# Splitting row maxima on VectorE right behind a group's last maximum, and their transposing matmul at step 5 of a slot

## The chip, the cores and the metric

The kernel runs on one core of a Trainium2 chip. The metric is the device time of one execution in microseconds (us). The profile is one further execution, recorded by the hardware profiler; all rows below come from it. TensorE, VectorE, ScalarE and GpSimd appear as PE, DVE, ACT and POOL, the queue that issues the DMAs as SP.

## What is computed

x has the shape (4, 512, 256). Three stages follow each other, each on the layer-normalized x:

```python
x = x + 0.5 * ffn(_layernorm(x), ...)      # 704 hidden rows, silu(gate) * up, then down
x = x + attention(_layernorm(x), Wq, Wk, Wv, Wproj)
x = x + 0.5 * ffn(_layernorm(x), ...)
# in the attention: 16 query heads, 4 key/value heads, head size 16, rotary embedding
scores = jnp.einsum('bhqd,bhkd->bhqk', q, k) * scale
scores = jnp.where(causal, scores, jnp.finfo(scores.dtype).min)
attn = jax.nn.softmax(scores, axis=-1)
y = jnp.einsum('bhqk,bhkd->bhqd', attn, v)
```

## The kernel before

Each engine has its own program, in order, and they meet at semaphores. The change lies in the attention (123.8 to 346 us of the span).

**Groups and slots.** The 4 batch entries b have 4 key/value heads g each; one such pair is a group, with 4 query heads. In this document groups are numbered 4b+g, 0 to 15. The attention is a table of steps: `STEPS` gives every b four slots of 11 steps each, and slots are numbered in the same way, 0 to 19. Group n passes through five slots:

- slot n: `scores(i)` for the steps i = 0 to 10 on PE (L604, then a causal matmul L609), and on DVE the reduction of each unit to negated row maxima, `row_max(i)` (L919), into `mneg`. The scores' PSUM banks are a ring of four, shared with the `job`s (projections, transposes); PE may take a bank only when its reader four places back is done (`take_bank`).
- slot n+1: `split_max` writes the 16 maxima of each row as three bf16 parts into `mpart` (four dependent operations on 128x16 elements, each waiting on `m_step` for the one ahead). `maxima` on PE (L621) transposes them into `m_bank`. `copy_max` on ACT (L1111) copies them to `mT`. SP then issues the three DMAs of `max_rows` (L363), which put them beside the queries in `qst`.
- slot n+2: `shifted(i)`, i = 0 to 9, on PE (L633) computes the scores once more, transposed and with the maximum subtracted, and `exps(i)` on ACT (L1119) takes the exponential. `shifted(0)` waits for the landing of `max_rows`. `shifted(i)` waits for `exps(i-2)`, as there are two banks. POOL masks the result (L1285).
- slot n+3: `values` (L648) into `pv_bank`.
- slot n+4: `outputs` at step 2 transposes into `m_bank`, the bank that `maxima` also uses, and `heads_out` on DVE behind `row_max(3)` (L928, L932) divides. `maxima` waits for `y_done` of that `heads_out`.

**Beside this**, for the next b, the first slots of a b carry the queries and keys through a rotary embedding, one tile of three (pos) per slot 1, 2, 3 of each b: `swap` on SP exchanges the halves by two DMAs (L337). POOL runs `rope` at steps 0 to 2 of a slot (L1218, L1220, L1223). ACT rounds (`high_q`, L1013, step 4), POOL subtracts (`rest_q`, L1227, step 5), ACT rounds again (`middle_q`, L1017, step 6), and POOL subtracts again (`low_q`, L1231, step 7). The results go through DRAM and come back by `read_q` (L357), which the first scores of a group wait for.

**Orders that matter.** SP issues strictly in its written order: for example `max_rows(b, 1)`, then `swap` of tile 2, a write, `max_rows(b, 2)`, then `read_q(b+1, 0)`. ACT takes in one step first its jobs, then `high_q` or `middle_q`, then `exps`, then `copy_max`. In the kernel before, `split_max` stands on POOL at step 3 (`SPLIT_AT`), behind the three `rope` operations, and `maxima` and `copy_max` at step 6 (`MAXIMA_AT`), so `copy_max` is behind `middle_q` and `exps(6)`.

At a b's first slot DVE has the last projected result to add (L947), then four normalizations `xn` (L738, before and behind `row_max(0)`), and PE's transposes of `xn` (L561) wait for them.

Of the kernel before, what the change touches and what calls it, by code (L numbers as in the profile page):

```python
# [23 lines left out]
ALU = mybir.AluOpType  # L24
# [4 lines left out]
HEADS, KV, HD = 16, 4, 16  # L29
# [7 lines left out]
UNITS_S = 11  # L37
# [43 lines left out]
S_BANKS, P_BANKS = 4, 2  # L81
VALUES_AT = [3, 5, 7, 9]
OUTPUTS_AT, HEADS_AT = 2, 3
SPLIT_AT, MAXIMA_AT = 3, 6


SUMS_AT, STATS_AT, AGGR_AT, DEVIATION_AT = (1, 5), [(2, 0), (2, 2), (2, 4), (2, 6)], (2, 8), (3, 9)
# [30 lines left out]
def live(b, g):  # L118
    return 0 <= KV * b + g < KV * B


def present(kind, b):
    if kind == "s":
        return 0 <= b < B
    if kind == "x":
        return 0 <= b < B
    if kind in ("qkv", "v"):
        return 0 <= b + 1 < B
    return 0 <= b - 1 < B
# [7 lines left out]
def build(nc, x, wq, wk, wv, wproj, w_gate, s_gate, w_up, s_up, w_down, s_down, rope, out):  # L137
    with ExitStack() as ctx:
# [3 lines left out]
        def sem(name):  # L142
# [68 lines left out]
                    for at in (8, 12))  # L211
# [3 lines left out]
        mneg = sb("mneg", [P, 2, 4, NT])  # L215
        m_rest = sb("m_rest", [P, 4, NT])
        mpad = [sb(f"mpart{i}", [P, P], BF16) for i in range(2)]
        mpart = [m[:, 0:PARTS * HEADS].rearrange("p (part a j) -> p part a j", part=PARTS, a=4) for m in mpad]
# [25 lines left out]
        delta_done, x_done = sem("delta_done"), sem("x_done")  # L244
# [22 lines left out]
        GU_PARTS = [(first, k) for first in range(0, 2 * FULL + 1, 4) for k in range(KC)]  # L267
        C_DMAS = 5
        PRIMED = 1
        primed = dict(pe=[down_done, mT_ready, pv_done], dve=[h_done, x_done, yl_done, y_done],  # L270
                      act=[o_done, mT_done], pool=[hl_done, ml_done])
        PADS = 5

        def ring_bank(b, key):
# [430 lines left out]
        def _(dve):  # L705
# [204 lines left out]
            def attention():  # L910
                def row_max(b, g, i):
                    j, heads = score_units()[i]
                    at = KV * b + g
                    keys = P * (j + 1)
                    if i == 0:
                        dve.wait_ge(ml_done, PRIMED + max(at - 1, 0))
                    dve.wait_ge(s_ready, UNITS_S * at + i + 1)
                    acc = ring_bank(b, ("s", g, i))
                    dve.tensor_reduce(mneg[:, g % 2, heads[0]:heads[-1] + 1, j],  # L919
                                      acc[:, 0:keys * len(heads)].rearrange("p (a k) -> p a k", k=keys),  # L920
                                      AX.X, ALU.max, negate=True).then_inc(smax_done, 1)

                def heads_out(b, g):
                    at = KV * b + g
                    dve.wait_ge(oT_ready, at + 1)
                    dve.wait_ge(y_done, PRIMED + at)
                    o = m_bank[:, :].rearrange("p (j h d) -> p j h d", j=NT, h=4)
                    dve.reciprocal(rec[:, :], m_bank[:, HD:512:VW]).then_inc(rec_done, 1)  # L928
                    dve.wait_ge(rec_done, at + 1)
                    inv = rec[:, :].rearrange("p (j h a) -> p j h a", j=NT, a=1).to_broadcast([P, NT, 4, HD])  # L930
                    dst = ytok[:, :, 64 * g:64 * g + 64].rearrange("p j (h d) -> p j h d", h=4)
                    dve.tensor_tensor(dst, o[:, :, :, 0:HD], inv, ALU.mult).then_inc(y_done, 1)  # L932

                def read_job(b, key):
                    kind, at = key
                    if kind == "x":
                        dve.wait_ge(xh_done, KC * (b + B + 1) + at + 1)
                        dve.tensor_tensor(xl[:, at, :], ring_bank(b, key)[:, :], xh[:, at, :].bitcast(F32),
                                          ALU.subtract).then_inc(xl_done, 1)
                    elif kind == "y":  # L940
                        dve.wait_ge(yh_done, KC * (b - 1) + at + 1)
                        dve.tensor_tensor(yl[:, at, :], ring_bank(b, key)[:, :], yh[:, at, :].bitcast(F32),
                                          ALU.subtract).then_inc(yl_done, 1)
                    elif kind == "proj":
                        dve.wait_ge(proj_ready, 2 * (b - 1) + at + 1)
                        rows = X[:, tiles(b - 1, 2 * at, 2), :]
                        dve.tensor_tensor(rows, ring_bank(b, key)[:, :].rearrange("p (a c) -> p a c", a=2), rows,  # L947
                                          ALU.add).then_inc(x_done, 1)

                def iteration(b):  # L950
                    for slot, i in STEPS:
                        if present("x", b):
                            for t in range(NT):
                                if (slot, i) == NORMALIZE_AT[t]:
                                    normalize_tile(b + B + 1, (b + 1) % B, t)
                        if present("s", b):
                            row_max(b, slot, i)
                        key = JOBS.get((slot, i))
                        if key and present(key[0], b):
                            read_job(b, key)  # L960
                        if i == HEADS_AT and live(b, slot - 4):
                            heads_out(b - 1, slot)
                        if present("x", b + 1):
                            n, c = b + B + 2, (b + 2) % B
                            if (slot, i) == SUMS_AT:
                                row_sums(n, c)
                            if (slot, i) in STATS_AT:
                                tile_stats(c, STATS_AT.index((slot, i)))
                            if (slot, i) == AGGR_AT:
                                aggregate(n)  # L970

                for p in range(2):
                    add_down(0, B - 1, p)
                for b in range(B + 1):
                    iteration(b)
# [191 lines left out]
        def _(pool):  # L1167
# [109 lines left out]
            def attention():  # L1277
# [7 lines left out]
                    pool.affine_select(out=view, in_=view, compare_op=ALU.is_ge, fill=0.0, base=0,  # L1285
                                       pattern=[[0, count], [1, P]], channel_multiplier=-1).then_inc(sel_done, 1)

                def split_max(b, g):
                    at = KV * b + g
                    pool.wait_ge(smax_done, UNITS_S * (at + 1))  # L1290
                    if at >= 2:
                        pool.wait_ge(mT_ready, PRIMED + at - 1)
                    m, to = mneg[:, g % 2, :, :], mpart[g % 2]
                    pool.tensor_copy(to[:, 0, :, :], m).then_inc(m_step, 1)
                    pool.wait_ge(m_step, 3 * at + 1)
                    pool.tensor_tensor(m_rest[:, :, :], m, to[:, 0, :, :], ALU.subtract).then_inc(m_step, 1)
                    pool.wait_ge(m_step, 3 * at + 2)
                    pool.tensor_copy(to[:, 1, :, :], m_rest[:, :, :]).then_inc(m_step, 1)
                    pool.wait_ge(m_step, 3 * at + 3)
                    pool.tensor_tensor(to[:, 2, :, :], m_rest[:, :, :], to[:, 1, :, :], ALU.subtract).then_inc(ml_done, 1)  # L1300

                def take_values(b, g):
                    at = KV * b + g
                    if g == 0:
# [6 lines left out]
                def iteration(b):  # L1311
                    for slot, i in STEPS:
                        if i == 0 and live(b, slot - 1):
                            take_values(b + (slot - 1) // KV, (slot - 1) % KV)
                        if i == SPLIT_AT and live(b, slot - 1):
                            split_max(b + (slot - 1) // KV, (slot - 1) % KV)
                        if live(b, slot - 2):
                            at = KV * b + slot - 2
                            exps = UNITS_P * at
                            if i == 4:  # L1320
                                wait_exp(exps + 4)
                                mask(at, 0, 4, 0, 512)
                            if i == 8:
                                wait_exp(exps + 8)
                                mask(at, 4, 4, 0, 512)
                                mask(at, 4, 4, 384, 512)
                            if i == 10:
                                wait_exp(exps + 10)
                                mask(at, 8, 4, 0, 256)
                        if present("qkv", b):  # L1330
                            for pos in range(TILES):
                                if (slot, i) in ROPE_AT[pos]:
                                    rope(b + 1, pos, ROPE_AT[pos].index((slot, i)))
                                if (slot, i) == REST_AT[pos]:
                                    rest_q(b + 1, pos)
                                if (slot, i) == LOW_AT[pos]:
                                    low_q(b + 1, pos)
                        if (slot, i) == DEVIATION_AT and present("x", b + 1):
                            deviation(b + B + 2)
# [45 lines left out]
```

## Time and profile before

| | us |
|---|---|
| median of 3 runs | 447.12 (445.72 to 447.23) |
| the profiled execution | 448.97 |
| its span, first to last instruction | 447.3 |
| attention, b = 0 (slots 0 to 3) | 123.8 to 175.4 |
| b = 1 | 175.4 to 231.4 |
| b = 2 | 231.4 to 285.9 |
| b = 3 | 285.9 to 329.8 |
| slots 16 to 17 | 329.8 to 346.3 |

The profiled execution lies 1.85 us above the median. A row of a timeline gives the start, the duration, the engine, the line and operation, the tile written and those read, the shapes, a count, and in brackets how long the engine sat idle ahead of it and what released it. In the list of waits stand the total, the count and the longest.

### The profile page before, as it was taken

The numbers are of one execution on the slowest core, as the hardware profiler recorded it, in microseconds if no ns is written. First come the engines' busy times: TensorE is split into PE (matmuls) and PEld (weight loads), VectorE is DVE, ScalarE is ACT, GpSimd is POOL, SyncE is SP. The second block draws the span as 40 slices with busy tenths as digits, with TensorE's granted clock in tenths as the row PEclk, the third lists the DMA queues.
The fourth block names the chain that finished last, engine by engine and source line by source line (L and its number), as shares of the span: only waits on it lengthen the run. The fifth ranks groups of instructions, "written<-read, shape, count | busy, mean of one in ns | idle before, by whom it ended". The sixth has DMA issues, their size and how long they took to land. (4 is left out here: it accounts for less than half of the span.)

```text
span 447.3 us, 6874 instructions
## 1 busy us (share of the span) xinstructions
PE 366.2 (82%) x2394; PEld 249.4 (56%) x2409; DVE 280.4 (63%) x522; ACT 213.0 (48%) x379; POOL 211.7 (47%) x304
## 2 busy tenths in 40 slices
PE   1599699989576785998789887899997659899992
PEld 1588587867443432554355433644552548778782
DVE  4967298848578555586567765687740217687733
ACT  2445145436213544575546665366656204654441
POOL 2526254456816675186753786333333005363442
PEclk9999899989767767899999999899998869999997
DMA  8800000012651434015341143411000000001011
GB/s 246 253 1 1 3 2 0 12 37 64 195 153 24 131 95 142 20 45 165 97 142 56 27 145 96 144 36 38 3 3 1 0 3 0 22 28 47 0 47 47
DMA packets 24306, 28.76 MB, mean 64 GB/s; under 512 B 5073, under 2 KB 20433, under 8 KB 24273
## 3 DMA queue, kind: packets, MB, share of 16 engines
q1 hardware_dynamic: 24272, 28.33, 21.2%
q8 instruction: 20, 0.33, 0.3%
q14 instruction: 14, 0.11, 0.1%
HBM read 13.44 MB, written 11.53 MB: 56 GB/s over the span
## 5 line engine op out<-in xcount | busy, mean ns | idle before, releaser
L919 DVE TENSOR_REDUCE mneg<-bank 128x1 f32<-128x384 f32 (+3 forms) x176 | 108.2, 638 | 58.8 <-PE bank L609 54.6
L1119 ACT ACTIVATE pT<-bank 128x512 f32<-128x512 f32 x160 | 90.2, 593 | 58.2 <-PE bank L633 58.1
L1237 POOL TENSOR_TENSOR hl<-hf,hh 128x512 fp32r<-128x512 f32 (+1 forms) x48 | 62.3, 1303 | 100.6 <-ACT hh L1058 100.5
L414 PE MATMUL bank<-xh,guh 128*128 128x512 f32 x176 | 72.9, 414 | 7.4 <-issue 7.4
L633 PE MATMUL bank<-qst,kst 99*128 99x512 bf16 (+3 forms) x256 | 63.7, 315 | 17.3 <-DMA qst<-mT 12.4
L604 PE MATMUL bank<-kst,qst 96*128 96x128 bf16 (+3 forms) x256 | 67.3, 325 | 9.2 <-DMA qst<-expand 7.9
L1050 ACT ACTIVATE sg<-bank,s_gu 128x512 f32<-128x512 f32 (+1 forms) x48 | 33.0, 688 | 83.9 <-PE bank L416 75.0
L416 PE MATMUL bank<-xl,guh 128*128 128x512 f32 x176 | 71.8, 408 | 0.0
L1285 POOL TENSOR_SCALAR_AFFINE_SELECT pT<-pT 128x512 f32<-128x512 f32 x64 | 39.5, 635 | 64.3 <-ACT pT L1119 64.0
L414 PE MATMUL bank<-dh,hh 128*128 128x256 f32 (+1 forms) x192 | 52.0, 300 | 11.5 <-POOL hl L1237 11.1
L802 DVE SCALAR_TENSOR_TENSOR hf<-bank,s_gu,sg 128x512 f32<-128x512 f32 (+1 forms) x48 | 35.6, 745 | 34.7 <-PE bank L416 23.9
L604 PEld LDWEIGHTS bank<-kst,qst 96*128 96x128 bf16 x256 | 23.9, 104 | 51.1 <-DVE mneg L919 22.0
L418 PE MATMUL bank<-dh,hl 128*128 128x256 f32 (+1 forms) x192 | 49.1, 284 | 0.0
L414 PEld LDWEIGHTS bank<-dh,hh 128*128 128x128 f32 (+1 forms) x192 | 36.9, 192 | 20.7 <-POOL hl L1237 17.0
L648 PE MATMUL bank<-pT,vtok 128*32 128x128 f32 (+3 forms) x512 | 47.9, 451 | 0.0
L414 PEld LDWEIGHTS bank<-xh,guh 128*128 128x128 f32 x176 | 34.9, 198 | 15.0 <-issue 7.8
L633 PEld LDWEIGHTS bank<-qst,kst 99*128 99x128 bf16 x256 | 20.5, 100 | 34.6 <-DMA qst<-mT 13.8
L609 PE MATMUL bank<-causal_b,ident_b 128*128 128x128 bf16 (+1 forms) x161 | 39.4, 245 | 0.0
L416 PEld LDWEIGHTS bank<-xl,guh 128*128 128x128 f32 x176 | 34.9, 199 | 6.6
L418 PEld LDWEIGHTS bank<-dh,hl 128*128 128x128 f32 (+1 forms) x192 | 37.1, 193 | 0.5
L1058 ACT ACTIVATE hh<-hf 128x512 fp32r<-128x512 f32 (+1 forms) x48 | 30.0, 626 | 2.8 <-DVE hf L802 2.4
L1218 POOL TENSOR_TENSOR parts<-q_raw,cs 128x512 f32<-128x512 f32 x11 | 14.1, 1280 | 30.1 <-DMA q_swap<-q_raw 30.1
(127 smaller groups left out, 551.9 us busy)
## 6 DMA issues: line engine op xcount, KB each, us to landing
qst<-expand SPq DMA_DIRECT2D x16, 384.0 KB, 4.0
expand<-parts SPq DMA_DIRECT2D x12, 384.0 KB, 3.2
q_swap<-q_raw SPq DMA_DIRECT2D x24, 128.0 KB, 2.4
expand<-parts SPq DMA_DIRECT2D x12, 256.0 KB, 3.3
out_dram<-X SPq DMA_DIRECT2D x4, 512.0 KB, 2.9
X<-L_attn_x_dram SPq DMA_DIRECT2D x1, 1536.0 KB, 8.7
expand<-parts SPq DMA_DIRECT2D x12, 128.0 KB, 3.6
kst<-expand SPq DMA_DIRECT2D x4, 384.0 KB, 3.8
```

The source lines that it names most:

```text
L414: pe.matmul(acc, ah, bh, start=start, stop=False, skip_group_check=check)
L416: last = pe.matmul(acc, ah, bl, start=False, stop=(stop and al is None), skip_group_check=check)
L418: last = pe.matmul(acc, al, bh, start=False, stop=stop, skip_group_check=check)
L604: pe.matmul(acc[:, keys * a:keys * a + keys], qst[0:QROWS, 4 * g + h, P * j:P * j + P], kst[0:QROWS, b % 2, g, 0:keys], start=(a == 0), st ...
L609: pe.matmul(diagonal, ident_b[:, :], causal_b[:, 0:n, :], start=False, stop=True, skip_group_check=True).then_inc(s_ready, 1)
L633: last = pe.matmul(p_bank[w % P_BANKS][:, col:col + n], kst[0:QROWS + PARTS, b % 2, g, P * kt:P * kt + P], qst[0:QROWS + PARTS, 4 * g + h, ...
L648: last = pe.matmul(pv_bank[VW * h:VW * h + VW, P * kt:T], vtok[:, kt, g, :], pT[:, g % 2, u, col:col + T - P * kt], start=(kt == 0), stop= ...
L802: dve.scalar_tensor_tensor(hf[0:rows, i % 2, :], gu_bank[u][0:rows, :], s_gu[0:rows, s:s + 1], sg[0:rows, i % 2, :], ALU.mult, ALU.mult).t ...
L919: dve.tensor_reduce(mneg[:, g % 2, heads[0]:heads[-1] + 1, j], acc[:, 0:keys * len(heads)].rearrange("p (a k) -> p a k", k=keys), AX.X, AL ...
L1119: act.activation(pT[:, g % 2, i, :], p_bank[w % P_BANKS][:, :], ACT.Exp, scale=float(HD) ** -0.5).then_inc(exp_done, 1)
L1237: pool.tensor_tensor(hl[0:rows, i, :], hf[0:rows, i % 2, :], hh[0:rows, i, :].bitcast(F32), ALU.subtract).then_inc(hl_done, 1)
L1285: pool.affine_select(out=view, in_=view, compare_op=ALU.is_ge, fill=0.0, base=0, pattern=[[0, count], [1, P]], channel_multiplier=-1).then ...
```

## The change

`split_max` moves from POOL to DVE. There it stands at step 10 of slot n itself, behind `row_max(10)` and behind the job read of that step. `SPLIT_AT` is gone. `MAXIMA_AT` is 5, for PE's matmul and for ACT's copy. The semaphore that says that the parts are ready is now primed by DVE. No DMA, no buffer and no semaphore is added.

```diff
-SPLIT_AT, MAXIMA_AT = 3, 6
+MAXIMA_AT = 5
...
+                def split_max(b, g):
+                    at = KV * b + g
+                    dve.wait_ge(smax_done, UNITS_S * (at + 1))
+                    if at >= 2:
+                        dve.wait_ge(mT_ready, PRIMED + at - 1)
+                    m, to = mneg[:, g % 2, :, :], mpart[g % 2]
+                    dve.tensor_copy(to[:, 0, :, :], m).then_inc(m_step, 1)
+                    dve.wait_ge(m_step, 3 * at + 1)
+                    dve.tensor_tensor(m_rest[:, :, :], m, to[:, 0, :, :], ALU.subtract).then_inc(m_step, 1)
+                    dve.wait_ge(m_step, 3 * at + 2)
+                    dve.tensor_copy(to[:, 1, :, :], m_rest[:, :, :]).then_inc(m_step, 1)
+                    dve.wait_ge(m_step, 3 * at + 3)
+                    dve.tensor_tensor(to[:, 2, :, :], m_rest[:, :, :], to[:, 1, :, :], ALU.subtract).then_inc(ml_done, 1)
...
+                        if i == UNITS_S - 1 and present("s", b):
+                            split_max(b, slot)
...
-                        if i == SPLIT_AT and live(b, slot - 1):
-                            split_max(b + (slot - 1) // KV, (slot - 1) % KV)
```

On ACT in slot 10 (b = 2), from `high_q` to the exponential of step 7. Before:

```order
L1013 ACTIVATE parts<-q_swap 128x512
L1119 ACTIVATE pT<-bank4 128x512
L1119 ACTIVATE pT<-bank5 128x512
L1017 ACTIVATE parts<-q_swap 128x512
L1119 ACTIVATE pT<-bank4 128x512
L1111 ACTIVATE mT<-bank7 48x128
L1119 ACTIVATE pT<-bank5 128x512
```

And after, where the lines have moved by 16:

```order
L1029 ACTIVATE parts<-q_swap 128x512
L1135 ACTIVATE pT<-bank4 128x512
L1135 ACTIVATE pT<-bank5 128x512
L1127 ACTIVATE mT<-bank7 48x128
L1033 ACTIVATE parts<-q_swap 128x512
L1135 ACTIVATE pT<-bank4 128x512
L1135 ACTIVATE pT<-bank5 128x512
```

The copy has passed one exponential and `middle_q`, which waits for POOL's `rest_q`.

On DVE from the end of slot 7 into slot 8, where b changes from 1 to 2. After (before, the four rows of L929 to L935 are not there):

```order
L919 TENSOR_REDUCE mneg<-bank 128x1
L961 TENSOR_TENSOR X<-bank,X 128x512
L929 CAST mpart<-mneg 128x16
L931 TENSOR_TENSOR m_rest<-mneg,mpart 128x16
L933 CAST mpart<-m_rest 128x16
L935 TENSOR_TENSOR mpart<-m_rest,mpart 128x16
L738 TENSOR_SCALAR xn<-X,mean,rstd 128x256 x2
L919 TENSOR_REDUCE mneg<-bank 128x4
L738 TENSOR_SCALAR xn<-X,mean,rstd 128x256 x2
```

The four operations of the split stand ahead of the normalizations and of the next group's first maximum.

## Rows read from the trace of the kernel before

**Rows 1.** The page: busy time by engine, and the granted clock.

```profile
PE 366.2 (82%) x2394; PEld 249.4 (56%) x2409; DVE 280.4 (63%) x522; ACT 213.0 (48%) x379; POOL 211.7 (47%) x304
PEclk9999899989767767899999999899998869999997
```

**Rows 2.** Waits of PE: total, times, longest in us.

```profile
PE bank L633 <- DMA qst<-mT: 12.4, 10, 2.1
...
PE bank L604 <- DMA qst<-expand: 7.9, 3, 4.4
...
PE bank L621 <- POOL mpart L1300: 5.2, 4, 2.8
PE bank L633 <- ACT pT L1119: 4.2, 5, 1.5
```

**Rows 3.** Timeline of ACT around two copies, in slots 1 and 10.

```profile
140.57 0.63 ACT L1013 ACTIVATE parts<-q_swap 128x512 bf16<-128x512 f32 x1 [2.68 <-POOL q_swap L1223]
...
143.21 0.25 ACT L1111 ACTIVATE mT<-bank 48x128 bf16<-48x128 f32 x1
...
261.87 0.63 ACT L1013 ACTIVATE parts<-q_swap 128x512 bf16<-128x512 f32 x1 [1.44 <-POOL q_swap L1223]
262.40 1.07 ACT L1119 ACTIVATE pT<-bank 128x512 f32<-128x512 f32 x2
264.58 0.63 ACT L1017 ACTIVATE parts<-q_swap 128x512 bf16<-128x512 f32 x1 [1.11 <-POOL q_swap L1227]
...
265.59 0.26 ACT L1111 ACTIVATE mT<-bank 48x128 bf16<-48x128 f32 x1
```

**Rows 4.** Timelines of SP and POOL: the swap and the rope of slot 10.

```profile
254.83 1.23 SPq L337 DMA_DIRECT2D q_swap<-q_raw  x2
...
257.98 1.28 POOL L1218 TENSOR_TENSOR parts<-q_raw,cs 128x512 f32<-128x512 f32 x1 [2.39 <-DMA q_swap<-q_raw]
...
260.57 1.26 POOL L1223 TENSOR_TENSOR q_swap<-parts,q_swap 128x512 f32<-128x512 f32 x1
```

**Rows 5.** Timelines of SP and PE: the queries of group 4 and its first scores.

```profile
171.28 0.50 SPq L357 DMA_DIRECT2D qst<-expand  x1
...
175.40 0.61 PE L604 MATMUL bank<-kst,qst 96*128 96x128 bf16 x4 [4.43 <-DMA qst<-expand]
```

**Rows 6.** Timelines of POOL and DVE where both work from SBUF at once.

```profile
103.20 1.62 POOL L1227 TENSOR_TENSOR q_swap<-q_swap,parts 128x512 f32<-128x512 f32 x1
...
103.72 1.65 DVE L814 TENSOR_TENSOR q_swap<-q_swap,cs 128x512 f32<-128x512 f32 x1
105.41 0.69 DVE L817 TENSOR_TENSOR q_swap<-parts,q_swap 128x512 f32<-128x512 f32 x1
...
396.36 0.73 DVE L738 TENSOR_SCALAR xn<-X,mean,rstd 128x256 f32 x2
...
397.01 1.47 DVE L738 TENSOR_SCALAR xn<-X,mean,rstd 128x256 f32 x1
...
397.03 1.29 POOL L1237 TENSOR_TENSOR hl<-hf,hh 128x512 fp32r<-128x512 f32 x1 [0.74 <-ACT hh L1058]
```

**Rows 7.** Timelines of DVE and POOL from slot 4 into slot 5.

```profile
190.17 1.89 DVE L919 TENSOR_REDUCE mneg<-bank 128x1 f32<-128x512 f32 x3 [0.65 <-PE bank L609]
...
190.99 1.28 POOL L1218 TENSOR_TENSOR parts<-q_raw,cs 128x512 f32<-128x512 f32 x1 [0.46 <-DMA q_swap<-q_raw]
...
193.59 1.27 POOL L1223 TENSOR_TENSOR q_swap<-parts,q_swap 128x512 f32<-128x512 f32 x1
```

**Rows 8.** Timeline of PE: the transposes of xn in slot 8.

```profile
234.50 0.63 PE L561 MATMUL bank<-ident,xn 128*128 128x128 f32 x4 [0.70 <-DVE xn L738]
```

**Rows 9.** Timelines of DVE and PE in slot 13: heads_out, and the scores of step 5.

```profile
301.09 0.42 DVE L932 TENSOR_TENSOR ytok<-bank,rec 128x256 f32<-128x256 f32 x1
...
302.06 0.22 PE L609 MATMUL bank<-causal_b,ident_b 128*128 128x128 bf16 x1
```

**Rows 10.** Groups of DVE by line: busy us, mean ns, idle ahead.

```profile
L877 DVE TENSOR_REDUCE mneg<-mneg 128x1 f32<-128x4 f32 x1 | 0.2, 156 | 0.0
```

**Rows 11.** Timeline of PE: the first shifted scores of group 15, slot 17.

```profile
338.35 1.03 PE L633 MATMUL bank<-qst,kst 99*128 99x512 bf16 x2 [1.75 <-DMA qst<-mT]
```

More of the change, by code:

```diff
@@ L269, in build @@
         PRIMED = 1
-        primed = dict(pe=[down_done, mT_ready, pv_done], dve=[h_done, x_done, yl_done, y_done],
-                      act=[o_done, mT_done], pool=[hl_done, ml_done])
+        primed = dict(pe=[down_done, mT_ready, pv_done], dve=[h_done, x_done, yl_done, y_done, ml_done],
+                      act=[o_done, mT_done], pool=[hl_done])
         PADS = 5
@@ L1286, in mask @@
                                        pattern=[[0, count], [1, P]], channel_multiplier=-1).then_inc(sel_done, 1)
[L1288 to L1300, printed above, removed]
                 def take_values(b, g):
```

## Prediction

> **What bounds the kernel now.** I read the page first: PE is busy 82% of the span and DVE 63%, so neither is simply full [rows 1]. The chain that ended last lies in the closing FFN and says nothing of the attention, so the next view is the list of PE's waits. Its first entry is the landing of the maxima's rows: `shifted(0)` waits 10 times, 12.4 us in all. `maxima` waits 4 times for POOL's split, 5.2 us. First scores wait 7.9 us for queries, 4.4 of it once. `shifted` waits 4.2 us for exponentials [rows 2]. Then I followed one slot through the timelines, to see what sets the landing.
>
> Slot 10 is the pattern. `copy_max` of group 9 starts at 265.59. Ahead of it on ACT stand `high_q` (261.87), `exps(4)` and `exps(5)` (262.40, for 1.07), then `middle_q`, which sat 1.11 us waiting for POOL, and `exps(6)` [rows 3]. `high_q` waited for the rope, whose first operation started at 257.98 behind its swap, and whose last ended at 261.83; that swap was issued at 254.83 [rows 4], directly behind the three DMAs of the copy before. So the copies form a loop that does not pass through PE: copy, its three DMAs, the swap (SP's order), rope on POOL, `high_q`, `exps(4)` and `(5)`, `middle_q`, `exps(6)`, next copy. It takes 12.9 us a turn, more than PE's work of such a slot, and PE waits once a slot. Slots 2 and 3, 6 and 7, 10 and 11 are bound by it. At its end stands a read of queries, issued at 171.28, that releases the scores of b = 1 at 175.40 [rows 5]. For b = 3, with no rope, PE's own work and a wait of 0.7 us at `shifted(0)` make up a slot of 9.6 us.
>
> **The gains, part by part.** Moving the copy ahead of `middle_q` and `exps(6)` puts it at the end of `exps(5)`: 262.40 + 1.07 = 263.47 instead of 265.59, 2.1 us earlier [rows 3]. Everything that hangs on the loop moves along, and a second turn moves by twice that.
>
> - b = 0: the copy in slot 1 has no exponentials ahead, only `high_q`, which ends at 141.20; it moves from 143.21, 2.0 us. It frees the matmul's wait of 2.8 us [rows 2, 3], but this is not added: what follows is the copy's landing. The copies in slots 2 and 3 move 2.1 and 2.0 more. `read_q`, behind the DMAs of the third copy, and the first scores of b = 1 [rows 5] move by the sum, **6.1 us**.
> - b = 1: the copy in slot 5 moves 1.7 (there `exps(5)` ends at 196.86, the copy started at 198.61), that in slot 6 2.1 more: **3.8 us** by slot 7, which leads through `high_q`, the exponentials and the y transposes to the projection and the next b.
> - b = 2: the same, **3.7 us**.
> - b = 3: slots 13 to 15 wait 0.7, 0.6 and 0.7 us for the landing. The copy moves 1.2 us, so the waits go, but something else is late next. Step 5's matmul now needs `heads_out` of the same slot. That ends at 301.51, and the scores of step 5 end about 302.2 [rows 9]; with PE 0.7 earlier and DVE later by the split, PE waits about 0.5. What is left is 0.2 a slot, **0.6 us**.
> - The last landing, a wait of 1.75 us [rows 11], comes one exponential earlier: **0.8 us**.
>
> POOL loses four operations a group (1.1 us ahead of `rest_q`), which brings `middle_q` and `exps(6)` forward. This keeps the wait for exponentials from taking the place of the one removed; I count it inside the turns above.
>
> **What the split costs on DVE.** No row shows these operations there. The nearest is a reduction of 4 elements, 0.156 us [rows 10], so four dependent ones take some 0.65 to 0.75 alone; POOL's own chain took 1.1, which is my upper bound without contention. I take 0.75. It hides where DVE waits for PE next: in slots 1 to 4, 6, 7, 10 and 11, where DVE sits idle 0.5 to 2.9 us before its next maxima. It does not hide in slots 8 and 12: PE already waits 0.70 for `xn` [rows 8], and the split is ahead of `xn` on DVE. Cost 0.75 in each, **1.5 us**.
>
> **Contention with POOL** is the larger term. An `xn` of 128x256 normally comes in a pair of 0.73 us, but the one that began with a POOL operation took 1.47, ending 0.16 behind it. A subtraction with both inputs in SBUF took 1.65 beside POOL's, and its neighbour without one 0.69 [rows 6]. So such a DVE operation sits out POOL's whole operation. In slot 5 the last maximum of group 4 ends near 190.86, just when the rope starts (190.99, or 0.5 earlier with the swap ahead), and three operations of 1.28 follow nearly back to back until 194.86 [rows 7]. Each of the four dependent operations can meet one: the split would end near 194.9, `row_max(0)` would start there instead of 190.8, and the scores of step 3, which need its bank, would come at 195.65 instead of 193.37: **2.3 us** of PE. Slot 9 is laid out alike. If only the two subtractions were held, the split would end at 193.3 and cost 0.65. At the bottom stands nothing (the split beside an idle POOL). I take 2.3, twice 4.6 in all, because the row of `xn`, an operation with one tensor input, was held too, and a cast is nearest to it.
>
> The Trainium skill, "SBUF — State Buffer", section "Who interferes with whom", states the rule that speaks against this change: a VectorE instruction with two SBUF inputs, or one in a two-port mode (copy and cast among them), and a GpSimd instruction that reads SBUF exclude each other for a whole instruction, and the later one waits. By that rule all four operations are held, 4.6 us in the sum; without it for casts the sum would hold 1.3. The trace agrees for `xn` and for subtractions, and has no cast of this kind.
>
> **Sum** against the profiled execution: -6.1 - 3.8 - 3.7 - 0.6 - 0.8 + 1.5 + 4.6 = -8.9, so 448.97 becomes 440.1. The median stands 1.85 below the profiled time: 447.12 - 8.9 = **438.2 us**.
>
> **Rivals.**
> - *Little contention.* Only the subtractions are held: -12.2, 434.9 us. No one is: -13.5, 433.6. For it: the rope's third operation starts 0.1 behind the second, a gap that DVE could win. Against: the rows of `xn`.
> - *The clock.* PE's granted clock is low from slot 1 into slot 4 (digits 6 and 7) [rows 1], and what follows is bound by PE. If it rises at the same time as before, some 6 us of work of slots 4 and 5 are done at 1.2 instead of 2.4 GHz, up to 3 us more: 441.2. Against: PE waits less there.
> - *The loop does not turn faster.* If the swap waited for something other than SP's order, the rope would keep its times, and the b = 0 to 2 terms would shrink to POOL's 1.1 us in each of six rope slots: -6.6 - 1.4 + 6.1 = -1.9, 445.2. Against: the swap is issued right behind the copy's DMAs.
> - *DVE becomes the bound (slower).* The place is the boundary of every slot. `maxima` at step 5 waits for `heads_out`, which is behind the split, and the normalizations are behind it too. Slots 8, 12 and 13 to 15 pay each microsecond of a longer split in full, 5 in all; at 2.6 us a split the gain of 8.9 is gone. At the 3.9 us of slot 5 everywhere the sum is -8.9 + 14.8 = +5.9: 453 us. Against: POOL has no rope at those boundaries.
>
> **How the numbers follow.** 0.55 for the forecast (438.2), 0.17 little contention (about 434.5), 0.12 the clock (441.2), 0.08 the loop (445.2), 0.08 slower (453). The range from 433.0 to 443.5 holds the first three with their bounds. A change of 0.5% (2.2 us) is about what a measurement of this kernel can tell. Under 444.9 lie the first three and a part of the loop's case: 0.86 faster; 0.07 the same, 0.07 slower.
>
> **What would show it.** In the profile after, the wait of `shifted` for the rows of `mT` should fall from 12.4 to under 3 us and that of L621 for `mpart` vanish, with a wait of L621 for `ytok` in its place (about 0.5 each in slots 13 to 15). The copies in slots 2 and 3 should stand 10.8 us apart instead of 12.9, and the first scores of b = 1 near 169.3. The split's operations should take 0.15 us each at most boundaries and over 1 us in slots 5 and 9. The transposes of `xn` in slots 8 and 12 should wait about 1.5. The forecast is wrong if copies keep a distance of 12.9 us, if the splits in slots 5 and 9 take under 1 us, or if a wait of over 1 us a slot for DVE appears in b = 3.

## The result, and the profile after

| | before | changed |
|---|---|---|
| median of all executions, us | 447.18 (445.72 to 451.03, 4 runs) | 435.08 (429.43 to 436.89, 4 runs) |
| ratio, 95% interval | | 0.9662 (0.9611 to 0.9713) |
| the profiled execution (its span), us | 448.97 (447.3) | 429.43 (427.7) |

The change is faster by 3.4%. Of the changed kernel's four executions two (436.40 and 436.89 us) count as slow, and the ratio leaves them out. The ratio times 447.18 is 432.1 us, 15.1 less than before. The forecast was 8.9 less, 438.2 us, with a range from 433.0 to 443.5: the sign is right, the gain was put too small by some 6 us, and 432.1 lies 0.9 under the range's lower end. Four further executions (below) gave a ratio of 0.9707, which is 434.1 us and 13.1 less: too small a forecast there too, by 4 us, but a time inside the range. The profiled execution, 429.43 us, is the fastest of all nine of the changed kernel.

The page after, against [rows 1]. PE waits less, DVE carries 64 more operations, and fewer of the clock digits of slots 1 to 4 stand below 8:

```profile
PE 357.2 (84%) x2394; PEld 242.6 (57%) x2409; DVE 291.7 (68%) x586; ACT 213.4 (50%) x379; POOL 198.8 (46%) x240
PEclk9899999999959688999999999999999969999996
```

PE's waits after, against [rows 2] (total, times, longest). Behind L919, lines have moved by 14 or 16.

```profile
PE bank L604 <- DMA qst<-expand: 6.6, 2, 3.6
...
PE bank L604 <- DVE mneg L919: 4.5, 5, 1.4
PE bank L633 <- DMA qst<-mT: 3.6, 3, 1.5
PE bank L561 <- DVE xn L738: 3.4, 3, 1.5
...
PE bank L633 <- ACT pT L1135: 1.8, 4, 0.9
...
PE bank L621 <- DVE ytok L946: 0.4, 2, 0.2
```

The wait for the maxima's rows fell from 12.4 to 3.6, that of L621 for POOL is gone, and its successor at `ytok` is only 0.4. That of 3.6 is above the 3 us that the prediction named as a sign. New is a wait of scores for `mneg`. Two of the five, 2.7 us, are in slots 5 and 9: `take_bank` behind a maximum that is behind the split. The other three, 1.8 us, are in slots 1 and 2; 1.4 of it stand behind DVE's reduction of 1.21 us at L725 and not behind the split.

ACT's copies after, in slots 1, 2 and 3 (timeline), against [rows 3]:

```profile
138.95 0.25 ACT L1127 ACTIVATE mT<-bank 48x128 bf16<-48x128 f32 x1
...
150.10 0.26 ACT L1127 ACTIVATE mT<-bank 48x128 bf16<-48x128 f32 x1
...
161.63 0.26 ACT L1127 ACTIVATE mT<-bank 48x128 bf16<-48x128 f32 x1
```

They stand 11.1 and 11.5 us apart. Before they stood 13.0 and 12.9 apart, so the loop turns 1.8 and 1.4 us faster, and the first copy itself stands 2.6 earlier in its b (16.8 us behind the first scores of b = 0, before 19.4; in two further profiles 18.6 and 17.1). The first scores of b = 1 start at 167.85 instead of 175.40; 1.7 of these 7.6 us lie ahead of the attention.

**The split in slot 5**, timelines of DVE and then of POOL, against [rows 7]:

```profile
182.19 0.90 DVE L929 CAST mpart<-mneg 128x16 bf16<-128x16 f32 x1
183.12 1.21 DVE L931 TENSOR_TENSOR m_rest<-mneg,mpart 128x16 f32<-128x16 f32 x1
184.36 0.17 DVE L933 CAST mpart<-m_rest 128x16 bf16<-128x16 f32 x1
184.57 1.12 DVE L935 TENSOR_TENSOR mpart<-m_rest,mpart 128x16 bf16<-128x16 f32 x1
185.62 2.34 DVE L919 TENSOR_REDUCE mneg<-bank 128x4 f32<-128x512 f32 x4
...
181.78 1.28 POOL L1234 TENSOR_TENSOR parts<-q_raw,cs 128x512 f32<-128x512 f32 x1
183.02 1.28 POOL L1236 TENSOR_TENSOR q_swap<-q_swap,cs 128x512 f32<-128x512 f32 x1
184.38 1.28 POOL L1239 TENSOR_TENSOR q_swap<-parts,q_swap 128x512 f32<-128x512 f32 x1
```

POOL's three rope operations end at 183.06, 184.30 and 185.66. DVE's first cast ends 0.03 us behind the first, its subtraction 0.03 behind the second. The second cast begins at 184.36, in the gap of 0.08 before POOL's third, and takes 0.17. The last subtraction sits out the third again. Of four operations three were held, and the chain took 3.5 us. PE then waits for its bank:

```profile
186.35 0.34 PE L604 MATMUL bank<-kst,qst 96*128 96x384 bf16 x1 [1.33 <-DVE mneg L919]
```

Slot 9 repeats it (0.96, 1.21, 0.17, 1.12, and a wait of 1.40). Over all 16 splits the groups of DVE show what a free one costs: the second cast, never held, has a mean of 174 ns, and four of them start to start take 0.84 us.

```profile
L931 DVE TENSOR_TENSOR m_rest<-mneg,mpart 128x16 f32<-128x16 f32 x16 | 4.9, 304 | 0.6
L935 DVE TENSOR_TENSOR mpart<-m_rest,mpart 128x16 bf16<-128x16 f32 x16 | 4.7, 294 | 0.6
L929 DVE CAST mpart<-mneg 128x16 bf16<-128x16 f32 x16 | 4.7, 291 | 0.4
L933 DVE CAST mpart<-m_rest 128x16 bf16<-128x16 f32 x16 | 2.8, 174 | 0.6
```

### The profile page after: what moved, and what is told of

Its sections match the earlier page's. It is cut to its first block and busy times, and to the rows that moved or that the text cites. A ratio compares the mean times of both kernels' runs of the same rounds, so it can differ in the third digit from the quotient of the medians.

```text
span 427.7 us, 6874 instructions
## 1 busy us (share of the span) xinstructions
PE 357.2 (84%) x2394; PEld 242.6 (57%) x2409; DVE 291.7 (68%) x586; ACT 213.4 (50%) x379; POOL 198.8 (46%) x240
## 5 line engine op out<-in xcount | busy, mean ns | idle before, releaser
L919 DVE TENSOR_REDUCE mneg<-bank 128x1 f32<-128x384 f32 (+3 forms) x176 | 106.7, 635 | 34.4 <-PE bank L609 32.4
L414 PE MATMUL bank<-xh,guh 128*128 128x512 f32 x176 | 72.0, 409 | 7.4 <-issue 7.4
L604 PE MATMUL bank<-kst,qst 96*128 96x128 bf16 (+3 forms) x256 | 65.5, 316 | 12.7 <-DMA qst<-expand 6.6
L633 PE MATMUL bank<-qst,kst 99*128 99x512 bf16 (+3 forms) x256 | 62.5, 308 | 6.9 <-DMA qst<-mT 3.6
L414 PE MATMUL bank<-dh,hh 128*128 128x256 f32 (+1 forms) x192 | 51.5, 297 | 11.8 <-POOL hl L1253 11.3
L414 PEld LDWEIGHTS bank<-xh,guh 128*128 128x128 f32 x176 | 34.4, 196 | 14.8 <-issue 7.8
L738 DVE TENSOR_SCALAR xn<-X,mean,rstd 128x256 f32<-128x256 f32 (+1 forms) x44 | 23.0, 576 | 2.1 <-POOL rstd L1218 1.8
```

Of the source, the lines that this page charges most:

```text
L414: pe.matmul(acc, ah, bh, start=start, stop=False, skip_group_check=check)
L604: pe.matmul(acc[:, keys * a:keys * a + keys], qst[0:QROWS, 4 * g + h, P * j:P * j + P], kst[0:QROWS, b % 2, g, 0:keys], start=(a == 0), st ...
L633: last = pe.matmul(p_bank[w % P_BANKS][:, col:col + n], kst[0:QROWS + PARTS, b % 2, g, P * kt:P * kt + P], qst[0:QROWS + PARTS, 4 * g + h, ...
```

## The experiments

### Each half alone, and the split left on GpSimd

*The split on VectorE, the copy still at step 6:*

```diff
-MAXIMA_AT = 5
+MAXIMA_AT = 6
```

> The split on VectorE as in the change, but the matmul and the copy of the maxima left at step 6. Theory 1 (the place of the copy shortens the loop of copy, DMAs, swap, rope): most of the gain is gone. Copies in rope slots stand about 11.8 us apart (12.9 before, 11.1 in the changed kernel), the held splits in slots 5 and 9 still take 3.5 us; 3 to 5 us faster than before, ratio 0.989 to 0.993. Rival (what counts is that GpSimd is rid of four operations a group): as fast as the changed kernel, 0.966.

Measured: 442.48 us, ratio 0.9886 (0.9852 to 0.992): 5 us faster, at the upper end of what was expected. Copies stand 12.1 to 12.7 us apart, `shifted` still waits 13.1 us for the maxima's rows, 10 times:

```profile
PE bank L633 <- DMA qst<-mT: 13.1, 10, 3.4
```

The held splits did not come out as expected. Here the split of slot 5 begins 0.10 us ahead of the rope, where in the changed kernel it begins 0.41 behind it (DVE, then POOL):

```profile
187.68 0.17 DVE L929 CAST mpart<-mneg 128x16 bf16<-128x16 f32 x1
187.89 1.21 DVE L931 TENSOR_TENSOR m_rest<-mneg,mpart 128x16 f32<-128x16 f32 x1
189.13 1.20 DVE L933 CAST mpart<-m_rest 128x16 bf16<-128x16 f32 x1
190.37 0.17 DVE L935 TENSOR_TENSOR mpart<-m_rest,mpart 128x16 bf16<-128x16 f32 x1
...
187.78 1.28 POOL L1234 TENSOR_TENSOR parts<-q_raw,cs 128x512 f32<-128x512 f32 x1 [0.47 <-DMA q_swap<-q_raw]
```

Two of four operations are held, the second cast among them; the chain takes 2.9 us instead of 3.5, and slots 5 and 9 take 11.17 and 11.27, 0.8 and 0.9 over the kernel before.

*The kernel before with nothing changed but the step:*

```diff
-SPLIT_AT, MAXIMA_AT = 3, 6
+SPLIT_AT, MAXIMA_AT = 3, 5
```

> The other half alone: matmul and copy at step 5, the split left on GpSimd at step 3 behind the rope. Theory 1: TensorE now waits 1 to 2 us for the split in each rope slot, but the loop has that slack; the copy comes 1.5 us earlier a turn, nothing is held in slots 5 and 9 and nothing stands ahead of the normalizations; about 12 us faster, ratio 0.97 to 0.98. Rival (GpSimd's four operations are what counts): no gain, 0.995 to 1.005.

Measured: 431.98 us, ratio 0.9638 (0.96 to 0.9675): 16 us faster, where 12 were expected. PE waits 12.4 us for POOL's split, and yet the run is 2.7 us faster than the whole change, which took 434.72 (0.9707, 0.9678 to 0.9736) beside it:

```profile
PE bank L621 <- POOL mpart L1300: 12.4, 7, 2.9
...
PE bank L633 <- DMA qst<-mT: 1.4, 2, 1.0
```

*The same with the split at POOL's step 0, ahead of the rope:*

```diff
-SPLIT_AT, MAXIMA_AT = 3, 6
+SPLIT_AT, MAXIMA_AT = 0, 5
```

> Split on GpSimd, but at step 0, ahead of the rope, with matmul and copy at step 5: no operation on VectorE is added. Theory 1: the early copy stays (copies 11 us apart), the 1.6 us of TensorE in slots 5 and 9 and the 1.2 us in slots 8 and 12 go, slots 13 to 15 keep their 0.7 each; the rope in slots 5 and 9 starts up to 1 us later. 4 to 7 us faster than the changed kernel, ratio 0.950 to 0.957. Rival (VectorE's place is what makes it fast): slower than the changed kernel.

Measured: 430.56 us, ratio 0.9614 (0.9575 to 0.9653). Slots 5 and 9 take 10.4 us each (changed: 12.0), b = 3 takes 42.1 (changed: 44.1). That is 4.2 us faster than the changed kernel beside it, as expected; the ratio was expected lower, at 0.950 to 0.957.

What follows: the place of the copy carries the gain. The split's move to DVE is worth 5 us at step 6. At step 5 it loses 2.7: it costs 3.2 us in slots 5 and 9 and 2 in b = 3, and slots 7 and 11 give only a part of that back.

### The two kernels profiled again

No edit. The changed kernel twice more, and the kernel before once more.

> The changed kernel once more, nothing edited, to see what differs from one profiled execution to the next. If the throttle's low stretches are tied to the kernel's own waits, the attention has the same low stretches as in the first profile (4 of them, none between 175 and 340 us) and the same length (199.3 us from the first scores to the first shifted scores of group 15) within 0.5 us; if they come by chance, they lie elsewhere and the length moves by 2 us or more.

> A third profile of the changed kernel, nothing changed. The two so far gave 199.3 and 204.1 us for the attention (slots 0 to 17). I expect 199 to 204.5, the splits of slots 5 and 9 at 3.4 to 3.7 us each with three of their four operations held, slots 5 and 9 at 11.9 to 12.1 us, and copies 10.7 to 11.5 us apart. If the hold were a matter of luck, one of the two splits would take under 1.5 us here and its slot 10.4.

> A second profile of the kernel before, nothing changed. It tells which lengths of the first one are its own and which came from where the low-clock stretches fell. If the gains in slots 7 and 11 are structural, slot 7 takes 17.4 to 18.0 us here (17.68 in the first profile) and slot 11 over 17.0 (18.57), the copies stand 12.9 to 13.4 us apart, and the first scores of b = 1 come 4.4 us behind PE's last work. If they are chance, slot 7 or slot 11 falls by over 1.5 us, to within 0.8 us of the changed kernel's 14.9. Slot 4 was 14.51 with a low stretch across it; I expect 13.4 without one. The part behind the attention was 108.9 us; I expect 106 to 109, set by the clock alone.

Measured: the changed kernel 434.72 us (ratio 0.9707, 0.9678 to 0.9736) and 436.93 (one run); before 449.23 (one run). All spans by stage:

| us | before | changed | mean difference | forecast |
|---|---|---|---|---|
| ahead of the attention | 123.8, 125.3 | 122.1, 122.9, 125.0 | -1.2 | 0 |
| b = 0 | 51.5, 51.6 | 45.7, 46.9, 45.7 | -5.5 | -6.1 |
| b = 1 | 56.0, 56.0 | 51.0, 52.5, 52.1 | -4.1 | -1.5 |
| b = 2 | 54.5, 53.0 | 51.0, 51.4, 53.0 | -1.9 | -0.65 |
| b = 3 | 44.0, 44.0 | 44.1, 45.6, 44.1 | +0.6 | +0.15 |
| last landing | 8.5, 8.5 | 7.6, 7.6, 7.6 | -0.9 | -0.8 |
| behind it | 108.9, 108.4 | 106.3, 106.1, 107.7 | -1.9 | 0 |
| sum | | | -15.0 | -8.9 |

Slots 5 and 9 take 12.0 us in all three profiles of the changed kernel, with three of four operations held each time, so the hold is no matter of luck; how many operations it takes in depends, as the run at step 6 shows, on where the split begins against the rope. Slot 7 takes 17.7 and 17.5 before and 15.0 three times after: its gain is real. What differs between two profiles of one kernel is the clock. Slot 11 of the kernel before, in its first and its second profile (busy times, then PEclk, DMA share, GB/s):

```profile
267.30:285.90 18.60, 15.03 (x113) 9.32 (x113) 9.27 (x16) 8.71 (x18) 11.98 (x20) 0.91 0.42 128
```

```profile
268.80:285.90 17.10, 13.74 (x114) 8.14 (x113) 9.27 (x16) 8.76 (x18) 12.04 (x20) 1.00 0.37 109
```

And b = 3 of the changed kernel, in its first and its second profile:

```profile
269.80:313.80 44.00, 41.21 (x357) 22.29 (x360) 35.60 (x78) 27.07 (x52) 10.69 (x20) 1.00 0.11 30
```

```profile
273.70:319.30 45.60, 42.79 (x357) 22.61 (x360) 35.81 (x78) 27.18 (x52) 10.69 (x20) 0.96 0.10 30
```

One low stretch, TensorE's clock at 1.2 instead of 2.4 GHz, adds 1.5 to 1.6 us where PE is the bound: 18.6 against 17.1, 45.6 against 44.0, and 15.4 (mean clock 0.89) against 13.8 in slot 8 of the third profile. A mean of 0.91 over 18.6 us is some 3.4 us at half the clock.

### What the held splits cost

Only the splits of groups 4 and 8, whose place is slots 5 and 9, go to POOL's step 0; the other 14 stay on DVE.

```diff
+ON_POOL = (4, 8)
...
-                        if i == UNITS_S - 1 and present("s", b):
+                        if i == UNITS_S - 1 and present("s", b) and KV * b + slot not in ON_POOL:
...
+                        if i == 0 and KV * b + slot - 1 in ON_POOL:
+                            split_max(b + (slot - 1) // KV, (slot - 1) % KV)
```

> The changed kernel, with only the splits of groups 4 and 8 done on GpSimd at step 0 of slots 5 and 9, ahead of the rope; the other fourteen stay on VectorE. Theory (three of four operations are held by the rope there, 3.5 us for a chain of 0.84): slots 5 and 9 fall from 12.0 to about 10.4 us each; the rope starts up to 1.1 us later, which costs at most 0.5 in the next slot. 2 to 3.2 us faster in all. Rival (the slots are long for another reason, such as the order of PE): they stay at 12.0.

Measured: 431.9 us, ratio 0.9671 (0.9604 to 0.9737). Slots 5 and 9 go from 11.96 and 12.03 to 10.41 and 10.39. The rows of POOL show group 4's split there, and the rope behind it:

```profile
186.53 0.22 POOL L1319 TENSOR_TENSOR mpart<-m_rest,mpart 128x16 bf16<-128x16 f32 x1
186.71 1.29 POOL L1236 TENSOR_TENSOR parts<-q_raw,cs 128x512 f32<-128x512 f32 x1
```

So the price of contention was 1.55 and 1.65 us of PE, where the forecast took 2.3 each. Slots 6 and 10 give 0.2 to 0.3 of it back (11.04 and 10.69 here, a mean of 10.77 and 10.49 in the changed kernel). The total is too coarse to show it: its interval overlaps that of the changed kernel.

### What GpSimd's relief is worth

The changed kernel, with four operations of the split's shapes on idle data back on POOL at step 3. Nothing waits for them.

```diff
+                        if i == 3 and live(b, slot - 1):
+                            like_split(KV * b + slot - 1)
```

> The changed kernel with four operations of the split's shapes put back on GpSimd at step 3, writing tiles that nobody reads. Theory (relieving GpSimd is the smaller second part, through the second rounding and the exponential of step 6): the copies keep their distance of about 11.1 us, slots 7 and 11 grow by 0.6 to 1.2 us each, slots 2, 3, 6, 10 by 0 to 0.5; 2 to 4 us slower than the changed kernel. Rival (GpSimd's load does not count, only the copy's place): within 0.5 us of it in every slot.

Measured: 434.78 us, ratio 0.9736 (0.9694 to 0.9778), against 0.9707 (0.9678 to 0.9736) of the changed kernel. Slots 6 and 10 grow by 0.8 to 1.1 and 0.4 to 0.7 us, and b = 3 does not (44.2). Slot 7, where 0.6 to 1.2 were expected, does not grow (14.8). Slot 11 takes 17.5 instead of 14.8 to 15.0, but two other things happen in it: the mean clock is 0.90, and the rope holds two operations of group 10's split, one of them the second cast:

```profile
259.49 1.29 DVE L937 CAST mpart<-m_rest 128x16 bf16<-128x16 f32 x1
```

The relief of POOL is worth 1.2 to 1.8 us in slots 6 and 10; what it is worth in slot 11 stays open. The intervals of the totals overlap.

### The splits ahead of the normalizations

The splits of groups 3, 7 and 11 go behind the four `xn` of the next b.

```diff
+                            if (slot, i) == NORMALIZE_AT[-1] and b > 0:
+                                split_max(b - 1, KV - 1)
...
-                        if i == UNITS_S - 1 and present("s", b):
+                        if i == UNITS_S - 1 and present("s", b) and (slot < KV - 1 or b == B - 1):
```

> The changed kernel, with the splits of groups 3, 7 and 11 put behind the four normalizations of the next slot instead of ahead of them. Theory (the split of 0.84 us is ahead of the normalizations that PE's transposes wait for): slots 8 and 12 fall by 0.8 to 1.2 us each (13.8 to about 12.8), PE's wait for xn from 1.5 to 0.7; 1.6 to 2.4 us faster. Rival (it moves the split's cost to the next maxima): no slot changes by over 0.3 us.

Measured: 433.72 us, ratio 0.9693 (0.9653 to 0.9733). The wait for `xn` falls back to what it was, a longest of 0.8:

```profile
PE bank L561 <- DVE xn L738: 2.2, 3, 0.8
```

Slot 8 goes from 13.81 only to 13.58, and b = 3 from 44.05 to 43.83. The added wait of 0.7 was real, but taking it away gives 0.2, as the rival said: behind it PE waits 0.32 us for `ytok` at L621 in both slots, where it did not wait before.

### One step earlier still

Once with the split on POOL at step 0 and once with the changed kernel's split on DVE:

```diff
-SPLIT_AT, MAXIMA_AT = 0, 5
+SPLIT_AT, MAXIMA_AT = 0, 4
```

> Split on GpSimd at step 0 and matmul and copy at step 4, one step ahead of the fastest so far. If the loop still binds in rope slots: the copy is behind the exponential of step 4 instead of 5, 0.6 us a turn, copies 10.5 us apart, 2 to 4 us faster than the version with step 5. Rival (heads_out of the same slot, at step 3, is not done when PE comes to the matmul): PE waits 0.5 to 1 us for ytok in slots 4 to 15, up to 8 us slower; TensorE's own work also bounds slots 13 to 15, where an earlier copy brings nothing.

```diff
-MAXIMA_AT = 5
+MAXIMA_AT = 4
```

> The changed kernel with the matmul and the copy at step 4 instead of 5; the split stays on VectorE. With the split on GpSimd at step 0 this same step was worth 4 us (430.6 to 426.4). Theory A (the loop is what counts, and it turns faster by one exponential): loop slots at 10.6 to 10.9 us, slots 5 and 9 still near 12.0 from the lock, attention 3 us shorter, about 431.5 us and a ratio of 0.964. Theory B (the forecast's slower rival at last): heads_out stands behind the split and four maxima, so the matmul at step 4 waits 0.5 to 1.2 us for VectorE in each slot with outputs, b = 3 grows from 44.1 to 46 us or more, slots 5 and 9 to over 12.5, and the time is 434.5 us or more, a ratio over 0.970.

Measured: with POOL's split **426.44 us, ratio 0.955 (0.9521 to 0.9579)**, the fastest of all, copies 10.5 to 10.9 us apart, slots 5 and 9 at 10.4. With DVE's split 437.6 us, ratio 0.9768 (0.9716 to 0.9819). Its loop turns fast too (slot 6 at 10.45), but `maxima` waits for `heads_out` behind the split, 11 times:

```profile
PE bank L621 <- DVE ytok L946: 7.9, 11, 2.0
```

```profile
292.13 0.22 PE L621 MATMUL bank<-ident_b,mpart 128*128 128x128 bf16 x1 [0.63 <-DVE ytok L946]
```

(the second row from slot 13's timeline; with POOL's split the whole of this wait is 1.5 us, 3 times). b = 3 takes 45.8 us instead of 44.1, slots 5 and 9 take 12.4 and 12.5. In this profile the ropes of slots 10 and 11 hold operations of the split too (one of 1.19 us; two of 1.27 and 1.20), and these slots take 11.4 and 16.0 instead of 10.5 and 14.9. Where the split leaves DVE alone the step is worth 3 to 4 us (ratio 0.9614 to 0.955, medians 430.56 to 426.44, in two rounds); where it does not, it gives nothing or loses (0.9707 to 0.9768, with intervals that overlap). The waits of `maxima` are the mechanism of the forecast's slower rival; at step 4 they take away what the step gives.

## Why the prediction came out as it did

**The loop: right in place, close in size.** The copies' distance in rope slots, 12.8 to 13.4 us before, is 10.7 to 11.7 in three profiles after. The means are 13.0 and 11.1, so 1.8 less where 2.1 was forecast. b = 0 gave 5.5 us for 6.1, in part at a higher clock (below), and how much of it is the clock's is not shown. The step alone brought the whole gain, and the rival in which the loop does not turn faster fell: the rope starts 5.2 to 5.8 us behind a copy before and 5.3 to 6.2 in the first two profiles after, so it moved along with the copy.

**The step that failed first: "PE waits once a slot", and with it "3.8 us by slot 7".** For b = 1 the forecast moved two copies and took away only the landing's waits. Slot 6 gave 2.6 us instead of 1.7, and slot 7 gave 2.6 instead of 2.1, together 5.2 instead of 3.8. In b = 2, slots 10 and 11 gave 2.4 and 2.1, 4.5 instead of 3.7. PE waited more than once in these slots, for what the list of its waits already named [rows 2]. Slot 6 before:

```profile
202.43 0.39 PE L633 MATMUL bank<-qst,kst 99*128 99x512 bf16 x1 [1.67 <-DMA qst<-mT]
...
212.20 0.39 PE L633 MATMUL bank<-qst,kst 99*128 99x256 bf16 x2 [0.87 <-ACT pT L1119]
```

After, PE does not wait in slot 6 at all: the second wait, for an exponential, went too. Before, PE's rows with a wait in slot 7:

```profile
215.40 0.39 PE L633 MATMUL bank<-qst,kst 99*128 99x512 bf16 x1 [1.21 <-DMA qst<-mT]
...
222.40 0.23 PE L621 MATMUL bank<-ident_b,mpart 128*128 128x128 bf16 x1 [1.09 <-POOL mpart L1300]
...
226.71 0.35 PE L414 MATMUL bank<-wph,hh 128*128 128x256 f32 x1 [1.06 <-DVE hl L942]
...
231.43 0.40 PE L604 MATMUL bank<-kst,qst 96*128 96x128 bf16 x4 [0.29 <-DMA qst<-expand]
```

And after:

```profile
208.72 0.63 PE L561 MATMUL bank<-ident,ytok 128*128 128x128 f32 x4 [0.52 <-DVE ytok L946]
...
211.14 0.39 PE L633 MATMUL bank<-qst,kst 99*128 99x384 bf16 x2 [0.19 <-ACT pT L1135]
...
214.55 0.35 PE L414 MATMUL bank<-wph,hh 128*128 128x256 f32 x1 [0.36 <-DVE hl L956]
```

With one of 0.4 for `hl` in both, the waits fall from 4.0 to 1.45 us, which is the slot's 2.6. Only the first of them is the landing's. What took the others away? With the split left on POOL at step 3 and the copy at step 5, PE waits once in slot 7, 2.57 us for the split, and once in slot 11, 1.64 (before 4.0 and 3.6, changed 1.45 and 1.1 to 1.5). So the copy's step alone takes away 1.5 and 2.0 us of waiting, and a split that is ready in time another 1.1 in slot 7 and under 0.6 in slot 11. The lengths of the two slots in that run, 17.45 and 16.52 us, do not show this, as the clock was low for a part of both. Busy times, then PEclk:

```profile
204.43:221.88 17.45, 14.74 (x114) 8.82 (x114) 9.31 (x17) 9.15 (x18) 12.01 (x20) 0.90 0.47 143
256.48:273.00 16.52, 14.74 (x113) 8.81 (x113) 9.31 (x17) 9.15 (x18) 11.82 (x20) 0.90 0.49 157
```

PE is busy 1.3 us longer there than in slot 7 of the changed kernel (13.47). With the split on POOL at step 0, and at the full clock, slot 7 takes 15.2.

**The second: contention at 2.3 us a slot.** Slots 5 and 9 paid 1.55 and 1.65, together 3.2 instead of 4.6. The mechanism was right, casts included. The size was off by one operation: the second cast won the gap behind POOL's second operation, the gap that the prediction gave to its rival, and the chain took 3.5 us instead of 4.0. That leaves 1.8 of the 2.3; for the last 0.2 I have no row. How many operations are held is not fixed: with the matmul and the copy at step 6 the split began ahead of the rope, two were held, and the price was 0.8 and 0.9. The row that the prediction calls a subtraction beside POOL's (L814, 1.65 us) is a multiplication; it too reads two tensors from SBUF. The rule cited from the Trainium skill ("SBUF — State Buffer", "Who interferes with whom") is borne out, for casts as for subtractions: a cast took 0.90 and 0.96 us beside POOL (1.20 in the run at step 6) and 0.17 in the gap, and each held one in slots 5 and 9 of the changed kernel ended 0.03 behind POOL's instruction.

**The third: nothing at all for the clock outside the attention.** The parts outside the attention have the same instructions and came out 3.1 us shorter, 1.2 of it ahead of the attention, where the profiles of the two kernels overlap (123.8 and 125.3 against 122.1 to 125.0). The part behind the last landing takes 108.9 and 108.4 us at a mean granted clock of 0.91 and 0.92 before; 107.7, 106.3 and 106.1 at 0.92, 0.93 and 0.95 after. The run with the splits behind the normalizations, which has the changed kernel's instructions there, took 108.9 at 0.93, so this is not a gain that the change brings each time. For b = 0 the clock is 0.76 before, twice, and 0.83, 0.79 and 0.84 after. The first profile of each kernel:

```profile
123.80:175.40 51.60, 36.19 (x202) 19.65 (x206) 33.46 (x63) 20.26 (x37) 29.16 (x47) 0.76 0.34 101
...
338.30:447.30 109.00, 89.09 (x516) 69.40 (x516) 54.86 (x98) 44.91 (x71) 37.45 (x37) 0.91 0.06 20
```

```profile
122.10:167.80 45.70, 34.66 (x202) 18.65 (x205) 35.68 (x79) 20.23 (x37) 25.71 (x31) 0.83 0.37 113
...
321.40:427.70 106.30, 86.53 (x516) 67.52 (x516) 52.74 (x98) 44.91 (x71) 37.59 (x38) 0.93 0.06 21
```

The rival of the clock saw it cost up to 3 us; it went the other way. Of that I can show the correlation, in five profiles, not the cause: no run changed the clock by itself.

**The other terms.** b = 3 was forecast at +0.15: it is +0.1 in the two profiles without a low stretch there. That sum hides two that cancel, as forecast: slot 12 longer by 0.7, slots 13 to 15 shorter by 0.6 together. The wait of L621 for `ytok` is 0.2 each rather than 0.5. The last landing gave 0.9 for 0.8. Slot 8 cost 1.15 instead of 0.75; its wait for `xn` went from 0.70 to 1.53 as forecast; of the other 0.4, 0.3 is the start that the queries held back before, a gain that slot 7 already counts. A free split took 0.84 for 0.75. In the slower rival, five places at 3.15 us more each are 15.75 and not 14.8, so its time is 454 us.

**The sum of the misses.** 2.6 us in b = 1 (1.4 in slots 6 and 7, 0.75 in slot 5, 0.5 in slot 4, where the clock differs), 1.3 in b = 2, 3.1 outside the attention and 0.1 in the last landing, less 0.6 in b = 0 and 0.45 in b = 3: 6.0 of the 6.1 between -8.9 and -15.0. Some 2 us of it is the choice of executions and no effect of the change: the profiled ones average 449.10 and 433.87 us, 15.2 apart, while the medians of the round with the repeat, 447.99 and 434.72, are 13.3 apart.

## What to carry to other kernels

When copies, DMAs and a third engine form a loop that does not pass through the busiest engine, its turn is what to shorten: moving one small copy ahead of two operations in an engine's order gave 3.6%, and moving the work that feeds it to another engine as well took 0.7% of that away. After following one wait through a slot, list every other wait in the slots behind it and ask of each whether the change takes it too; and leave room in the range for the clock: between profiles of one kernel the attention differed by up to 4.8 us here, and the slots in which it differed were mostly those with a low clock. A chain of small dependent operations on DVE is dear beside a POOL that works back to back from SBUF, and whatever is queued behind it pays.

## What was not expected of the hardware

- One kernel's attention took 199.3, 204.0 and 202.5 us in three profiles, at a mean granted clock of 0.95, 0.93 and 0.94, and one low stretch (0.91 over 18.6 us) costs 1.5 us in a slot that PE bounds.
- A held DVE operation of 0.17 us ends 0.03 us behind POOL's, and a gap of 0.08 us between two of POOL's is enough for one to pass at its full speed, in all six splits of slots 5 and 9 in three profiles. Which of the four it is depends on the start: begun 0.10 us ahead of POOL's first operation instead of 0.41 behind it, the split had the first and the last free and cost half as much.
- PE can wait 12.4 us in all for POOL's split, 7 times, in a kernel that is 2.7 us faster than one in which that wait does not exist: the waits took the place of others, for the landing and the exponentials.
